# Low-rank A factors fetched whole and split tile by tile, and router logits transposed by VectorE, in a two-layer expert and adapter kernel

**Profile.** One profiled execution on the slowest core, in us unless ns is written; L12 is line 12 of the kernel. 1 busy time (PEld: TensorE's weight loads), 2 busy tenths in 40 slices (PEclk: granted clock), 3 DMA queues, 4 the chain that ended last, 5 costly groups with the idle time before them and its releaser, 6 DMA issues.

```text
span 978.5 us, 19145 instructions
## 1 busy us (share of the span) xinstructions
PE 964.6 (99%) x5382; PEld 864.0 (88%) x5382; DVE 629.1 (64%) x1980; ACT 217.6 (22%) x331; POOL 237.3 (24%) x455
## 2 busy tenths in 40 slices
PE   7999999999999999999999999999999999999997
PEld 5878888799999999999999999999999999999997
DVE  5786654776666666666666666666666666666662
ACT  4544444221111111111111111111111111111111
POOL 2000101232223222222222222222222222223112
PEclk9999999999999999999999999999999999999999
DMA  8889977877667766676666666667666666666643
GB/s 277 280 282 232 322 272 235 221 196 199 188 187 199 193 193 196 196 196 194 188 183 196 186 191 189 189 186 195 190 191 192 182 185 185 190 184 195 186 138 97
DMA packets 156981, 197.60 MB, mean 202 GB/s; under 512 B 88403, under 2 KB 117844, under 8 KB 155540
## 3 DMA queue, kind: packets, MB, share of 16 engines
q1 hardware_dynamic: 110304, 99.36, 37.6%
q10 hardware_dynamic: 29092, 53.05, 17.5%
q0 software_dynamic: 17552, 44.79, 14.3%
HBM read 137.48 MB, written 59.64 MB: 201 GB/s over the span
## 4 chain that ended last, share of the span: by engine, by line
PE 95%; DVE 3%; DMA 1%; issue 0%; ACT 0%; SPq 0%; DVEq 0%; ACTq 0%
PE acc L1208 26%; PE rot L1118 9%; PE rot L1119 9%; PE rot L1120 9%; PE acc L1118 7%; PE acc L1119 7%; PE acc L1120 7%; PE aux L1119 4%; PE aux L1118 4%; PE aux L1120 4%; PE rot L1192 2%; PE aux L1192 1%; PE acc L1192 1%; DVE t_blocks L984 1%; PE rot L1132 1%; DMA a_sb<-a 1%
## 5 line engine op out<-in xcount | busy, mean ns | idle before, releaser
L1208 PE MATMUL acc<-wd,z_hi 128*128 128x272 f32 x1364 | 227.7, 288 | 0.0
L1208 PEld LDWEIGHTS acc<-wd,z_hi 128*128 128x128 f32 x1364 | 195.0, 188 | 0.8
L1119 PE MATMUL rot<-wg,xs_hi 128*128 128x480 f32 (+3 forms) x384 | 144.1, 375 | 0.0
L1120 PE MATMUL rot<-wg,xs_lo 128*128 128x480 f32 (+3 forms) x384 | 143.8, 374 | 0.0
L1118 PE MATMUL rot<-wg,xs_hi 128*128 128x480 f32 (+3 forms) x384 | 143.8, 374 | 0.0
L1208 PE MATMUL acc<-wd,z_lo 128*128 128x272 f32 x682 | 140.8, 287 | 0.0
L984 DVE STREAM_TRANSPOSE t_blocks<-t_rep 32x64 f32<-32x64 f32 x512 | 121.0, 236 | 7.7
L485 POOL DMA_DIRECT2D out<-res x124 | 62.4, 503 | 189.2 <-DVE res L1044 174.1
L453 POOL DMA_DIRECT2D xt_in<-x_scratch x128 | 69.3, 541 | 153.6 <-issue 153.6
L1208 PEld LDWEIGHTS acc<-wd,z_lo 128*128 128x128 f32 x682 | 106.4, 188 | 0.0
L995 DVE STREAM_TRANSPOSE t_blocks<-td_rep 32x32 f32<-32x32 f32 x480 | 97.4, 203 | 7.2
(11 more groups left out here) (237 smaller groups left out, 1552.2 us busy)
## 6 DMA issues: line engine op xcount, KB each, us to landing
act_scratch<-y ACTq DMA_DIRECT2D x31, 704.0 KB, 4.1
z<-act_scratch ACTq DMA_DIRECT2D x124, 176.0 KB, 4.5
b_sb<-b_scratch SPq DMA_DIRECT2D x128, 128.0 KB, 2.6
b_sb<-b_scratch SPq DMA_DIRECT2D x128, 120.0 KB, 2.4
b_sb<-b_scratch SPq DMA_DIRECT2D x128, 96.0 KB, 2.3
adn_sb<-adn_scratch SPq DMA_DIRECT2D x64, 176.0 KB, 4.5
x_scratch<-y_out SPq DMA_DIRECT2D x8, 1024.0 KB, 5.0
xt_in<-x_scratch POOLq DMA_DIRECT2D x128, 64.0 KB, 2.3
```

What stands on the lines that cost most here:

```text
L1119: nc.tensor.matmul(out, wh, xl, start=False, stop=False, skip_group_check=True)
L1120: return nc.tensor.matmul(out, wl, xh, start=False, stop=last, skip_group_check=True)
L1208: mm = nc.tensor.matmul(down_ps[h], part[:, f], wd[:, w, h * DH:(h + 1) * DH], start=(f == 0 and part is z_hi and w == 0), stop=False, ski ...
```

**Starting point.**

- time, median of 3 runs (lowest to highest): 980.52 us (980.16 to 983.03)
- the profiled execution: 979.97 us, span 978.5 us
- TensorE matmuls busy: 964.6 us, 99% of the span
- VectorE busy: 629.1 us, 64%
- ScalarE busy: 217.6 us, 22%
- share of TensorE in the chain that ended last: 95%
- TensorE's waits, longest: 5.6 us before the first matmul, then 0.8, 0.8, 0.5, 0.5, 0.3, 0.3 us
- granted clock of TensorE: 0.999
- a transpose by VectorE of 32 partitions x 64 columns: 236 ns
- bytes moved by DMA: 197.60 MB

**Computes.**

```python
def layer0(x, language_ids, W, Wr, A, B):        # 8 experts of rank 16
    base = jnp.einsum('btd,od->bto', x, W)
    logits = jnp.einsum('btd,ed->bte', x, Wr)
    logits = logits + bias[:, None, :]           # 5.0 on the expert of the sequence's language
    topw, topi = jax.lax.top_k(logits, 2)
    weights = jax.nn.softmax(topw, axis=-1)
    gates = jnp.sum(jax.nn.one_hot(topi, 8) * weights[..., None], axis=-2)
    h = jnp.einsum('btd,erd->bter', x, A)
    return base + 2.0 * jnp.einsum('bter,bte,eor->bto', h, gates, B)

def layer1(x, W_gate, W_up, W_down, A_gate, B_gate, A_up, B_up, A_down, B_down, lora_indices):
    # 16 adapters of rank 16, one for each sequence; width F = 1376
    def lora_add(base, inp, A, B):
        t = jnp.einsum('bri,bni->bnr', A[lora_indices], inp)
        return base + jnp.einsum('bor,bnr->bno', B[lora_indices], t) * 0.5
    gate = lora_add(jnp.einsum('bnh,fh->bnf', x, W_gate), x, A_gate, B_gate)
    up = lora_add(jnp.einsum('bnh,fh->bnf', x, W_up), x, A_up, B_up)
    act = jax.nn.silu(gate) * up
    return lora_add(jnp.einsum('bnf,hf->bnh', act, W_down), act, A_down, B_down)

x = x + layer0(x, ...)
x = x + layer1(x, ...)
```

**Modification.** The factors A of the adapters (gate and up: `agu`; down: `adn`) are no longer loaded, split and stored in layer 0. They are gathered for each tile as they lie in the input, into `a_sb` and `adn_sb`, and ScalarE and VectorE split them there for each tile (`a_hi`, `a_lo`, `adn_hi`, `adn_lo`). 19 pieces instead of 25 are split in layer 0, in another order.
The router's logits are no longer copied out of PSUM by ScalarE and turned by four TensorE transposes in each chunk: VectorE transposes 32 rows of them straight from PSUM into `logit_t`, four instructions of 32 x 128 for each chunk. TensorE waits for these before it writes the next chunk's logits.

```diff
-OTHERS = ([("agu", h, 0) for h in range(2)] + [("adn", q, 0) for q in range(4)] + [("bdn", 0, 0)]
-          + [("bgu", h, fb) for h in range(2) for fb in range(NB)])
+OTHERS = [("bdn", 0, 0)] + [("bgu", h, fb) for h in range(2) for fb in range(NB)]
 N_WGU = KD * 3
 
-PIECES = [p for n in range(N_WGU) for p in (OTHERS[n], ("wgu", n // 3, n % 3))] + [OTHERS[N_WGU]]
+PIECES = [p for n in range(N_WGU // 2) for p in (OTHERS[n], ("wgu", 2 * n // 3, 2 * n % 3), ("wgu", (2 * n + 1) // 3, (2 * n + 1) % 3))]
+PIECES += [OTHERS[N_WGU // 2]]
...
-BEFORE, BEHIND = (0,) * 8, (2, 4, 4, 4, 4, 4, 3, 0)
-STORES = {"agu": 1, "adn": 1, "bdn": 2, "bgu": 1}
+BEHIND = (2, 3, 3, 2, 3, 3, 3, 0)
+STORES = {"bdn": 2, "bgu": 1}
...
-    a_dram = scratch("a_scratch", (E1, P, KD * 2 * 2 * R1))
-    adn_dram = scratch("adn_scratch", (E1, P, NF * 2 * R1))
...
-        adn_sb = sb("adn_sb", [P, NA, 2 * NF * R1], F32R)
+        a_sb, adn_sb = sb("a_sb", [P, NA, KD * 2 * R1]), sb("adn_sb", [P, NA, NF * R1])
...
-        logitT = sb("logitT", [2 * E0, N], where=only0)
+        logit_t = sb("logit_t", [P, SUB, SEQ], where=only0)
...
+        def a_parts():
+
+            hi, low = (w[:, :, 0:AW].rearrange("p k (a c) -> p a k c", a=NA) for w in (wg_hi, wg_lo))
+            return hi, low, a_sb[:].rearrange("p a (k c) -> p a k c", k=KD)
+
+        def adn_parts(f0, f1):
+
+            both = wd[:].rearrange("p (f two) c -> p f two c", two=2)[:, f0:f1]
+            hi, low = (both[:, :, h, D:].rearrange("p f (a r) -> p a f r", a=NA) for h in range(2))
+            return hi, low, adn_sb[:, :, f0 * R1:f1 * R1].rearrange("p a (f r) -> p a f r", r=R1)
...
-                    sp.dma_start(wg[:, :, 2 * R1 * j:2 * R1 * j + 2 * R1].bitcast(F32),
-                                 a_dram[bass.ds(e, 1)].rearrange("e p (k c) -> (e p) k c", c=2 * R1)).then_inc(a_landed, 16)
+                    sp.dma_start(a_sb[:, j], agu[:, bass.ds(e * (KD * 2 * R1), KD * 2 * R1)]).then_inc(a_landed, 16)
...
-                    sp.dma_start(adn_sb[:, j].bitcast(F32),
-                                 adn_dram[bass.ds(e, 1)].rearrange("e p c -> (e p) c")).then_inc(adn_landed, 16)
+                    sp.dma_start(adn_sb[:, j], adn[:, bass.ds(e * (NF * R1), NF * R1)]).then_inc(adn_landed, 16)
...
-                    sp.wait_ge(t_summed, i + 1)
+                    sp.wait_ge(a_lo_done, i + 1)
                     gather_a(two)
                 if at >= 2 and has(at, -1):
                     earlier_two = adapters(i - 1)
-                    sp.wait_ge(adn_copied, i - 1)
+                    sp.wait_ge(adn_lo_done, i - 1)
...
-            act.wait_ge(logitT_summed, 1)
-            nc.scalar.copy(logitT[:], rot[0:2 * E0, 1, :]).then_inc(logitT_copied, 1)
...
+            def a_hi(i):
+                after(act, t_summed, i)
+                act.wait_ge(a_landed, 16 * NA * (i + 1))
+                hi, _, src = a_parts()
+                nc.scalar.copy(hi, src).then_inc(a_hi_done, 1)
...
-                place_adn(i)
-
-            def place_adn(i, w0=0, w1=2 * NF):
+                adn_hi(i)
+
+            def adn_hi(i, f0=0, f1=NF):
                 after(act, down_summed, i)
                 act.wait_ge(adn_landed, 16 * NA * (i + 1))
-                nc.scalar.copy(wd[:, w0:w1, D:].rearrange("p f (b r) -> p b f r", b=NA),
-                               adn_sb[:, :, w0 * R1:w1 * R1].rearrange("p b (f r) -> p b f r", r=R1)).then_inc(adn_copied, 1)
+                hi, _, src = adn_parts(f0, f1)
+                nc.scalar.copy(hi, src).then_inc(adn_hi_done, 1)
...
                     for q in WD_ORDER[:4]:
                         split_wd_hi(q)
+                    a_hi(1)
                     silu(0, s, 0)
...
+                        a_hi(i + 1)
                         tile_hi(i + 1, 1 - s)
                     split_act(i - 1)
...
+            def a_lo(i):
+                dve.wait_ge(a_hi_done, i + 1)
+                hi, low, src = a_parts()
+                lo(low, src, hi, a_lo_done)
+
+            def adn_lo(i, f0=0, f1=NF, n=0):
+                dve.wait_ge(adn_hi_done, i + 1 + n)
+                hi, low, src = adn_parts(f0, f1)
+                lo(low, src, hi, adn_lo_done)
...
-                dve.wait_ge(logit_turned, c + 1)
-
-                shares = aux[:, 0:SUB * 2 * E0].rearrange("p (s two e) -> p s two e", s=SUB, two=2)
+                dve.wait_ge(logitT_summed, c + 1)
+
+                for q in range(P // SEQ):
+                    nc.vector.transpose(logit_t[SEQ * q:SEQ * q + SEQ],
+                                        rot[0:SEQ, 1, :].rearrange("p (s q t) -> p s q t", s=SUB, q=P // SEQ)[:, :, q]).then_inc(logit_turned, 1)
+                dve.wait_ge(logit_turned, P // SEQ * (c + 1))
+
+                shares = logit_t[:, :, 0:2 * E0].rearrange("p s (two e) -> p s two e", two=2)
                 nc.vector.tensor_tensor(logit[:], shares[:, :, 1], bias[:, c * SUB:(c + 1) * SUB, :],
                                         ALU.add).then_inc(gate_step, 1)
...
+                        a_lo(i + 1)
                         tile_lo(i + 1, 1 - s)
...
                         split_z(i - 1)
+                        adn_lo(i - 1)
                         hidden(i, s, 0, at)
...
-                    if k == 2:
-                        if c == 0:
-                            pe.wait_ge(consts_done, 3)
-                        pe.wait_ge(logitT_copied, c + 1)
                     mm = product(rot[:, 0, :], both((a0_hi, a0_lo), k), both(X, k), k == 0, k == KD - 1)
-                    if k == 2:
-                        for s in range(SUB):
-                            turned = nc.tensor.transpose(aux[:, 2 * E0 * s:2 * E0 * (s + 1)], logitT[:, s * P:(s + 1) * P],
-                                                         ident[0:2 * E0, 0:2 * E0])
-                        turned.then_inc(logit_turned, 1)
                 mm.then_inc(h_summed, 1)
...
+                    pe.wait_ge(logit_turned, P // SEQ * (c + 1))
                     router(c + 1)
 
-            pe.wait_ge(split_lo_done, N_WGU)
+            pe.wait_ge(split_lo_done, NP)
...
-                    pe.wait_ge(adn_copied, i + 1)
+                    pe.wait_ge(adn_lo_done, i + 1)
...
-                    pe.wait_ge(a_landed, 16 * NA * (i + 1))
+                    pe.wait_ge(a_lo_done, i + 1)
```

More of the change, by code:

```diff
@@ L38 @@
 WGU_COLS = ((0, 1024), (1024, 1024), (2048, 2 * F - 2048))
-OTHERS = ([("agu", h, 0) for h in range(2)] + [("adn", q, 0) for q in range(4)] + [("bdn", 0, 0)]
-          + [("bgu", h, fb) for h in range(2) for fb in range(NB)])
+OTHERS = [("bdn", 0, 0)] + [("bgu", h, fb) for h in range(2) for fb in range(NB)]
 N_WGU = KD * 3
-PIECES = [p for n in range(N_WGU) for p in (OTHERS[n], ("wgu", n // 3, n % 3))] + [OTHERS[N_WGU]]
+PIECES = [p for n in range(N_WGU // 2) for p in (OTHERS[n], ("wgu", 2 * n // 3, 2 * n % 3), ("wgu", (2 * n + 1) // 3, (2 * n + 1) % 3))]
+PIECES += [OTHERS[N_WGU // 2]]
 NP = len(PIECES)
 NSTAGE = 4
-BEFORE, BEHIND = (0,) * 8, (2, 4, 4, 4, 4, 4, 3, 0)
-STORES = {"agu": 1, "adn": 1, "bdn": 2, "bgu": 1}
+BEHIND = (2, 3, 3, 2, 3, 3, 3, 0)
+STORES = {"bdn": 2, "bgu": 1}
 def stored_before(n):
-    return sum(STORES[PIECES[m][0]] for m in range(n % 4, n, 4))
+    return sum(STORES[OTHERS[m][0]] for m in range(n // 3 % 2, n // 3, 2))
 def stored_all(s):
-    return sum(STORES[PIECES[m][0]] for m in range(2 * s, NP, 4))
+    return sum(STORES[OTHERS[m][0]] for m in range(s, len(OTHERS), 2))
 def build(nc, xT, lang, adapter, w0, a0, b0, wr, wgu, wdn, agu, adn, bgu, bdn, out):
@@ L215, in build @@
         h_summed, h_copied = sem("h_summed"), sem("h_copied")
-        logitT_summed, logitT_copied, logit_turned = sem("logitT_summed"), sem("logitT_copied"), sem("logit_turned")
+        logitT_summed, logit_turned = sem("logitT_summed"), sem("logit_turned")
         gate_step, shifted, ex_done = sem("gate_step"), sem("shifted"), sem("ex_done")
@@ L226, in build @@
         yx_stored, res_landed, out_stored = sem("yx_stored"), sem("res_landed"), sem("out_stored")
-        a_landed, adn_landed, bd_landed, adn_copied = sem("a_landed"), sem("adn_landed"), sem("bd_landed"), sem("adn_copied")
+        a_landed, adn_landed, bd_landed = sem("a_landed"), sem("adn_landed"), sem("bd_landed")
+        a_hi_done, a_lo_done, adn_hi_done, adn_lo_done = sem("a_hi_done"), sem("a_lo_done"), sem("adn_hi_done"), sem("adn_lo_done")
         b_landed = [sem(f"b_landed{fb}") for fb in range(NB)]
@@ L244, in build, with pieces_of @@
         block = ctx.enter_context(nc.Block())
[L246 to L251, removed]
-            return range(first, first + BEHIND[c])
-        def pieces_of(c):
-            return range(pieces_before(c).start, pieces_behind(c).stop)
+        def pieces_of(c):
+            first = sum(BEHIND[:c])
+            return range(first, first + BEHIND[c])
+        def a_parts():
[5 more added lines that the diff above has]
```

(33 more changed lines are left out.)

**Effect.** Run time stayed within half a per cent, down by 0.35%.

| | before | changed |
|---|---|---|
| time, median (lowest to highest), 7 runs each | 980.52 us (978.42 to 983.03) | 976.70 us (976.06 to 978.54) |
| ratio, 95% interval | | 0.9965 [0.9953, 0.9976] |
| the profiled execution: time, span | 979.97, 978.5 us | 978.54, 977.0 us |
| VectorE busy | 629.1 us | 660.4 us |
| ScalarE busy | 217.6 us | 208.8 us |

The change makes the kernel 0.35% faster. A ratio here is the kernel's time divided by that of the kernel before. The execution that was profiled is the slowest of the seven, so its trace has losses in it that the median need not have.

What follows compares the result with a forecast made beforehand. TensorE, busy for 99% of the span, was taken to bound the kernel. The terms -4.3 + 0.9 + 0.3 = -3.1 us gave 977.4 us, range 975.4 to 979.9 us.

Steps and rivals of the forecast that it cites:

- a gain on TensorE: Layer 0: four logit transposes leave TensorE in each of 8 chunks, 0.54 us a group, 4.3 us in all.
- two new waits: TensorE waits about 0.9 us more in the third chunk and 0.3 us in the first tile of layer 1.
- The third chunk: Layer 0: TensorE's 0.33 us wait for VectorE grows by about 0.9 us, as TensorE arrives 0.54 us sooner.
- the piece that I took off VectorE's list: Third chunk: VectorE loses one piece of 0.89 us, set against the four transposes it gains.
- my 1.2 us: Third chunk: estimate for VectorE's four added transposes, from the 236 ns of a 32 x 64 one.
- The first tile of layer 1: First silu moves from 174.77 to about 178 us, behind the split of the second tile's A; costs 0.3 us.
- The per-tile splits: Layer 1: splits of A add roughly one microsecond of VectorE to a 25.1 us slot, between work with slack.
- The strongest case against me: Fixed order makes a new 0.2 us wait in each of 32 tiles: +3.3 us, 983.8 us; slower given 0.06.

**Why the prediction was right, and where its terms were off.**

The kernel came out at 976.7 us, 0.35% faster than before (ratio 0.9965 [0.9953, 0.9976]). I had forecast 977.4 us, as the difference of a gain on TensorE and two new waits. The direction, the bounding engine and the place of both waits were right. The size of one wait was not, and a loss behind it, which came in some executions only, was not foreseen. That the sum came within 0.7 us is in part luck, for the gain and the wait were both put too low.

**Main cause.** TensorE bounds the kernel, and 32 of its instructions went. A chunk of layer 0 in which nothing waits took 19.39 us before and takes 18.77 us now. With the transposes put back on TensorE, and the rest of the change kept, it took 19.36 us, so all but 0.03 us of it is the transposes'. For eight chunks that is 5.0 us. I had 4.3 us, from 0.54 us a group as the starts beside the transposes show it; the other 0.08 us lie elsewhere in the chunk. The first chunk does not always give its share, though: it hangs on when TensorE's first matmuls pick up speed. Where they did so early, at about 9 us, the first B product came at 26.13 us in the changed kernel and at 24.63 us with the transposes back on TensorE: with the transposes on its list VectorE was late, and TensorE waited 0.86 us for it.

**The third chunk.** I expected TensorE's wait of 0.33 us for VectorE to grow by 0.9 us. It grew by 1.5 us, to 1.83 us. The term that was off most is the piece that I took off VectorE's list. I subtracted one of 0.89 us, but the change deals the pieces out anew: four of 704, 1024, 704 and 1024 columns, 3.87 us on VectorE, gave way to three of 1024, 3.40 us. Only 0.47 us went. VectorE's first piece and what follows the last, before and then in the changed kernel:

```profile
60.13 0.88 DVE L713 TENSOR_TENSOR parts<-stage,parts 128x704 fp32r<-128x704 f32 x1
...
64.00 0.68 DVE L951 TENSOR_TENSOR hg_sb<-h_sb,rot 128x512 f32<-128x512 f32 x1
```
```profile
61.07 1.22 DVE L700 TENSOR_TENSOR wg<-stage,wg 128x1024 fp32r<-128x1024 f32 x1
...
64.47 0.68 DVE L945 TENSOR_TENSOR hg_sb<-h_sb,rot 128x512 f32<-128x512 f32 x1
```

The four VectorE transposes took 1.36 us from their start to the next instruction's, against my 1.2 us. The two give 0.89 us, and the distance of the B products of chunks 2 and 3, which VectorE sets, grew by 0.87 us (19.88 to 20.75 us). TensorE's own work in the chunk shrank by 0.62 us, where I had counted 0.54 us, and 0.87 + 0.62 is the 1.5 us.

**The half clock.** Behind that wait the granted clock stood at 1.2 GHz, the lower of its two levels, until shortly after 70 us, the matmuls started 0.43 us apart instead of 0.23 us, and the next chunk took 20.4 us instead of 18.8 us. No term of mine had this 1.6 us. Both profiled executions of the changed kernel show it, but at least four of the seven that were timed had none: their mean granted clock is 0.999, which leaves room for 1.5 us of lost clock, and the stretch costs 1.7 us. The Trainium skill, "TensorE: Matmul & The Clock Gate", section "Part 1: The HAM clock gate", says that this gate on the clock goes by how busy the engine has been and passes two levels only, half and full. The traces agree: apart from stretches that contain a step, the granted clock reads 0.50 (68 to 70 us) or 1.00.

With VectorE's three subtractions left out of the third chunk, wait and half clock went together, chunks 2 to 4 were 3.6 us shorter in the trace, and the kernel took 973.9 us. With one piece of 1024 columns moved to the next chunk and everything computed, the wait was 0.70 us, the clock stayed up in the profile, and the kernel took 975.3 us. So VectorE's list in that chunk is what took part of the gain back. That the half clock comes from the wait is not as firmly shown: it stood behind the wait in both profiles of the changed kernel and in neither of these two, but it is absent from at least four executions of the changed kernel too. In the profiled executions it took 3.0 us: the two distances behind chunk 2 are 3.6 us over the usual, where before they were 0.6 us over. Where the clock stayed up it should take 1.4 us: the 20.75 us from chunk 2 to chunk 3 are 2.0 us over the usual 18.77 us, where before that distance and the next were the 0.6 us over. With the 0.4 us less behind chunk 8 the sum is then -5.0 + 1.4 - 0.4 = -4.0 us, and the measured difference is -3.8 us, 2.3 to 4.6 us by the interval; with the half clock it is -2.4 us. None of the four executions at 0.999 was profiled, so that the wait alone stands in them is worked out, not seen.

**The first tile of layer 1.** I expected the first silu to slip behind the gather of A to about 178 us and cost TensorE 0.3 us. It slipped to 176.83 us, and TensorE waited 0.33 us. A matmul 14 us further on, before and in the changed kernel, shows the loss:

```profile
191.67 0.44 PE L1192 MATMUL aux<-b_sb,st 128*128 128x384 f32 x1 [0.47 <-DVE st L988]
```
```profile
191.15 0.44 PE L1187 MATMUL aux<-b_sb,st 128*128 128x384 f32 x1 [0.48 <-DVE st L983]
```

Counted from the eighth chunk's B product (163.18 and 162.06 us) it comes 0.6 us later than before. It does not show at the end: from that B product on, the span is 815.3 us before and 814.9 us after, because the tiles behind make up for it.

**The per-tile splits.** I expected them to cost nothing in the 32 slots, at roughly one microsecond of VectorE for each. They take 0.43 and 0.52 us of VectorE in a tile, its busy share rose from 64% to 68%, and they cost nothing: from the matmul shown above to the end the changed kernel takes 785.9 us, where it was 786.8 us. The gain of 0.9 us is the adapters' part's (0.02 to 0.03 us a slot, 0.2 us at the end); its cause is open. The strongest case against me, a new wait of 0.2 us in every tile, did not come about.

**The two parts are not additive.** This I had missed altogether. The transposes' move to VectorE alone, with the adapters' A still split and stored in layer 0, made the kernel slower: 983.5 us, ratio 1.0039 [1.0020, 1.0057]. The adapters' part alone, A gathered as it lies and split for each tile, gave 978.1 us, ratio 0.9983 [0.9973, 0.9994]. Together they give 0.9965, where the product of the two would be 1.002. Moving the transposes to VectorE adds 1.32 us to its list in each chunk, and with the old pieces still on that list TensorE waited 2.31 us in the third chunk and 0.94 us in the sixth. The adapters' part takes six of 25 pieces off VectorE and ScalarE in layer 0, and the sixth chunk's wait goes with them. That the removed pieces pay for part of the transposes is shown in the traces for these two chunks. But from the first to the eighth chunk's B product the profiled executions take 136.3 us before, 136.9 and 135.7 us with one part each, and 135.0 us with both: that is 1.3 us of the 5.6 us by which the parts fail to add up. Why the median of the router's part alone is 3.6 us above its own profiled execution is open, and so is a little over 1 us of what the adapters' part gives alone.

**What to carry to other kernels.**

Work that leaves the bounding engine is worth its full price only where the engine that takes it has slack at that point of its fixed list: add up that list for the heaviest stage, with the new widths of the pieces and not just their number. Count also that a wait can cost more than its length, because TensorE may run at half clock behind it, as it did here in some executions. And when a change has two parts, one may be worth making only because the other makes room for it, so measure each alone before dropping either.

**What the runs showed of the hardware that was not expected.**

- The clock fell behind waits of 1.83 us (two executions of the changed kernel) and 2.31 us, each time with a cost of about 1.6 us in the chunk that follows. It stayed up behind waits of 0.33, 0.70, 0.94 and 1.56 us, and in at least four of seven executions of the changed kernel, by their mean granted clock of 0.999.
- The same code comes to full pace at different times. TensorE's matmuls ran 0.43 us apart until about 13.8 us in the profiled execution of the kernel before, until 15.4 us in that of the changed kernel, and only until about 9 us in a second one of it, while the granted clock reads 1.00 in all three; over all profiled kernels, the base product of the first chunk began anywhere from 13.3 to 15.7 us. The Trainium skill, "TensorE: Matmul & The Clock Gate", section "Part 1: The HAM clock gate", says that the number of slow matmuls at a kernel's start varies from run to run; these traces agree. The 2.4 us between the earliest and the latest are more than half of the effect that was to be measured.
- VectorE's transpose of 32 x 128 straight from PSUM took 306 ns, against 236 ns for 32 x 64 in SBUF. The Trainium skill, "VectorE: DVE Perf Modes", section "The three transpose paths", says that VectorE transposes 32 x 32 blocks only; here the logits of a chunk took four instructions, each of four such blocks, 1.32 us in all, where the same work had cost TensorE 0.6 us.
